# Order of the first loads in a decoder layer: identity before x, two weights before the bias columns

## The edit

The load of x and the making of the identity change places on GpSimd. On SyncE's queue Wq and Wk go first, then the seven columns, then the other weights. Wq and Wk have a semaphore each: TensorE waits for the identity alone, then for Wq before its transposes and for Wk before its own. ScalarE's scaling of one bias, and its wait for the columns, move behind the fold, and its wait for all constants is gone. The instructions themselves and what they compute stay.

```diff
+        first_weight = [sem(f"first_weight{i}") for i in range(2)]
...
         N_EARLY = 2
-        N_FIRST_DMAS = N_EARLY + len(columns)
+        N_FIRST_DMAS = len(columns)
...
         @block.sync
         def _(sp):
-            for tile, src in columns:
-                sp.dma_start(tile[:], src).then_inc(first_in, 16)
             for n, (tile, src) in enumerate(weights):
                 sp.dma_start(tile, src.rearrange("(k p) n -> p k n", p=P)).then_inc(
-                    first_in if n < N_EARLY else rest_in, 16)
+                    first_weight[n] if n < N_EARLY else rest_in, 16)
+                if n == N_EARLY - 1:
+                    for column, col_src in columns:
+                        sp.dma_start(column[:], col_src).then_inc(first_in, 16)
...
         @block.gpsimd
         def _(pool):
-            for b in range(2):
-                pool.dma_start(x_in[:, b, :, :], w["x"][b].rearrange("(t p) n -> p t n", p=P)).then_inc(
-                    x_loaded[b], 16)
-
             def after(ins):
                 ins.then_inc(consts, 1)
             nc.gpsimd.memset(ident[:], 0.0)
             nc.gpsimd.drain()
             after(nc.gpsimd.affine_select(out=ident[:], in_=ident[:], compare_op=ALU.not_equal, fill=1.0,
                                           base=0, pattern=[[-1, P]], channel_multiplier=1))
+            for b in range(2):
+                pool.dma_start(x_in[:, b, :, :], w["x"][b].rearrange("(t p) n -> p t n", p=P)).then_inc(
+                    x_loaded[b], 16)
             after(nc.gpsimd.memset(rel_k4[:], 0.0))
...
             def fold_scores():
 
-                pe.wait_ge(first_in, 16 * N_FIRST_DMAS)
+                pe.wait_ge(first_weight[0], 16)
                 turn_weight("TQ", w_q)
+                pe.wait_ge(first_weight[1], 16)
                 turn_weight("TK", w_k)
...
-            pe.wait_ge(consts, N_CONSTS)
+            pe.wait_ge(consts, 1)
             fold_scores()
             rounds(round_)
...
+            fold_scores()
             act.wait_ge(first_in, 16 * N_FIRST_DMAS)
-            act.wait_ge(consts, N_CONSTS)
             nc.scalar.mul(cb_qs[:], cb_q[:], XSCALE)
             self_wait(act)
-            fold_scores()
             act.wait_ge(f_emptied, f_job("U") + 1)
             rounds(round_)
```

## What the kernel has to compute

```python
# x: (16, 256, 512)
x = x + attn(_layernorm(x), Wq, bq, Wk, bk, Wv, bv, Wo, bo)
x = x + xattn(_layernorm(x), ctx, ctx, mask, wq, bq, wk, bk, wv, bv, wo, bo, rel_k, rel_v)
x = x + ffn(_layernorm(x), Wq, keys, W_in, W_out, in_a, in_b, out_a, out_b)

def attn(x, Wq, bq, Wk, bk, Wv, bv, Wo, bo):
    Q, K, V = x @ Wq + bq, x @ Wk + bk, x @ Wv + bv
    raw = einsum('bqd,bkd->bqk', Q, K) * scale
    # softmax of raw (causal), of Q on K averaged over 4, and of the 64 largest of raw, each times V
    return (w_attn + c_attn + s_attn) / 3.0 @ Wo + bo
```

## Where the time went without the edit

| | |
|---|---|
| median of 3 runs | 2598.54 us |
| profiled execution | 2598.18 us, span 2596.4 us |
| PE busy | 2411.5 us (93%) |
| DVE busy | 2037.2 us (78%) |
| ACT busy | 1128.8 us (43%) |
| POOL busy | 1080.3 us (42%) |
| 0 to 14.8 us | PE busy 0.00 us, DMA share 0.76, 257 GB/s |
| 1500 to 2596.4 us | PE busy 1043.79 us, DVE busy 1072.86 us, DMA share 0.96 |

### Its profile

How to read it: one execution, slowest core, us unless ns; L and a number is a source line. 1 busy time by engine, 2 the same in 40 slices (tenths; PEclk the granted TensorE clock), 3 DMA queues, 4 the chain that set the end, 5 groups by cost and what they waited for, 6 DMA issues and landing times. The chain is left out here.

```text
span 2596.4 us, 40787 instructions
## 1 busy us (share of the span) xinstructions
PE 2411.5 (93%) x12856; PEld 1333.4 (51%) x12856; DVE 2037.2 (78%) x5965; ACT 1128.8 (43%) x2617; POOL 1080.3 (42%) x1564
## 2 busy tenths in 40 slices
PE   6889999999999999999988799999999999999985
PEld 4456655656566656665645344444444444444432
DVE  0466766777676776777664489999999999999997
ACT  1256666666666666666666221222222222222221
POOL 1133333333333333333332345555555555555552
PEclk9999999999999999999989899999999999999998
DMA  3034545444544545454446599999999999999996
GB/s 110 15 115 128 163 145 143 128 144 143 150 135 134 160 134 151 119 145 148 148 139 198 208 370 379 383 382 384 384 387 389 390 385 381 385 383 383 385 375 260
DMA packets 292741, 622.47 MB, mean 240 GB/s; under 512 B 162352, under 2 KB 163376, under 8 KB 292528
## 3 DMA queue, kind: packets, MB, share of 16 engines
q0 software_dynamic: 83968, 438.34, 44.4%
q1 hardware_dynamic: 174768, 80.85, 11.6%
q10 hardware_dynamic: 33792, 100.67, 11.3%
HBM read 577.80 MB, written 142.61 MB: 277 GB/s over the span
## 5 line engine op out<-in xcount | busy, mean ns | idle before, releaser
L1186 DVE CUSTOM_DVE_ANT_0 scores<-s_bank,added 128x512 f32<-128x512 f32 x512 | 350.2, 687 | 230.3 <-PE s_bank L661 185.4
L1501 PE MATMUL l_bank<-fold,xn_tf 128*128 128x512 f32 x992 | 435.5, 592 | 0.0
L996 ACT ACTIVATE probs<-scores,nmx 128x512 f32<-128x512 f32 x512 | 373.2, 729 | 129.4 <-DVE nmx L1186 125.4
L1479 POOL DMA_INDIRECT out_rows<-rows_out,rows_now x256 | 271.4, 1060 | 355.3 <-PE out_ps L1547 286.7
L1002 ACT COPY prob_t<-t_bank 128x512 f32<-128x512 f32 x512 | 299.3, 585 | 226.6 <-PE t_bank L671 226.1
L593 POOL TENSOR_TENSOR added<-mask_add,band 128x136 f32<-128x136 f32 (+1 forms) x512 | 247.6, 485 | 337.4 <-DVE nmx L1186 336.5
L1470 POOL DMA_INDIRECT in_rows<-rows_in,rows_now x256 | 310.3, 1212 | 134.3 <-DVE hid L1740 66.8
L639 PE MATMUL a_bank<-fold 128*128 128x256 f32 (+1 forms) x1024 | 305.2, 442 | 20.7 <-ACT fold L917 7.0
L671 PEld LDWEIGHTS t_bank<-ident,probs 128*128 128x128 f32 x2048 | 235.9, 141 | 165.5 <-issue 107.7
L671 PE MATMUL t_bank<-ident,probs 128*128 128x128 f32 x2048 | 313.4, 279 | 5.3 <-ACT prob_t L1002 3.2
L1593 ACT COPY sims<-l_bank 128x512 f32<-128x512 f32 x124 | 72.7, 586 | 555.5 <-PE l_bank L1501 555.5
(11 more groups left out here) (193 smaller groups left out, 3509.9 us busy)
## 6 DMA issues: line engine op xcount, KB each, us to landing
rows_in<-in_in_b_dram ACTq DMA_DIRECT2D x16, 2048.0 KB, 8.7
rows_out<-in_out_a_dram ACTq DMA_DIRECT2D x16, 2048.0 KB, 9.0
rows_in<-in_in_a_dram ACTq DMA_DIRECT2D x16, 1024.0 KB, 8.1
rows_out<-in_out_b_dram ACTq DMA_DIRECT2D x16, 1024.0 KB, 5.2
rel_scratch<-rel_pad SPq DMA_DIRECT2D x16, 640.0 KB, 3.0
band<-rel_scratch SPq DMA_DIRECT2D x512, 20.0 KB, 2.3
prob_scratch<-probs SPq DMA_DIRECT2D x512, 20.0 KB, 2.6
near<-prob_scratch SPq DMA_DIRECT2D x64, 156.1 KB, 3.1
```

The costliest lines, as they stand in the source:

```text
L996: nc.scalar.activation(prob_tile(s % PSLOTS), scores[:, s % 2, :], ACT.Exp, bias=nmx[:, s:s + 1], scale=-1.0, accum_out=lsum[:, s:s + 1]). ...
L1186: nc.vector.tensor_tensor_reduce(out=scores[:, s % 2, :], in0=s_bank[s % HPT][:, 0:L], in1=added[:, s % 2, :], scale=-1.0, scalar=-NEG, op ...
L1479: nc.gpsimd.indirect_dma_start(out_rows[:, h, :], None, rows_out, bass.IndirectOffsetOnAxis(rows_now[:, odd, h:h + 1], 0)).then_inc(out_lo ...
L1501: ins = nc.tensor.matmul(l_bank[c % 2][:], xn_t[:, k, :], fold[:, k, c * BANK:(c + 1) * BANK], start=(k == 0), stop=(k == KD - 1))
```

## On the chip

Run time stayed within half a per cent, down by 0.21%.

The changed kernel takes 2594.57 us (median of 21 runs) against 2598.64 us of the kernel before (21 runs beside them); the two medians lie 4.1 us apart. The ratio over all these runs is 0.9979 with a 95% interval of 0.997 to 0.9987: 2598.64 x 0.0021 = 5.5 us faster, between 3.4 and 7.8 us. Single runs of either kernel lie as far apart as 2590.19 to 2604.42 us (before) and 2585.15 to 2596.68 us (after), so the small difference needs the many runs, and the traces are needed to see where it arises. The profiled execution of the changed kernel took 2595.07 us, with a span of 2593.3 us.

The account below looks back on a forecast made before the run. The prediction took TensorE's start, newly bound by the identity, to shift the whole chain behind it: 7 to 9 us sooner, taken as 7.5 us net, so 2598.5 - 7.5 = 2591.0 us, between 2587.8 and 2594.8.

Parts of the forecast that it names:

- the 7.5 us that the forecast took for the start: Whole kernel: net gain expected from TensorE's earlier start, 7.5 us off 2598.5 us.
- A shift of TensorE's start passes to the end: From the first fold on: work is a chain, so an earlier TensorE start should reach the first round and the end.
- TensorE starts 7 to 9 us sooner, bound by the identity: First transposes, at 14.85 us before: start 7 to 9 us sooner, with the identity, at 5.8 or 7.9 us, the new bound.
- The gap of 4.4 us: GpSimd's identity, behind its memset: if the gap follows the memset, identity at about 5.8 us; if it ends at fixed time, 7.9.
- Wq lands at 5.0 us: First weight load, weights first and x held back: lands at 0.74 + 1.6 + 2.7 = 5.0 us.
- Wk at 7.7 us, there when it is wanted: Second weight load: lands at 7.7 us, in time because the 16 transposes of Wq take 3.65 us.
- the forecast's 2.7: Weight loads at the start: Wk lands 2.7 us after Wq, taken as the price of 1 MB.
- Half a microsecond for ScalarE's table: ScalarE's 1.28 us table load, perhaps now at its first eviction: costs about half a microsecond with four banks to fill.
- x and the columns late, but harmless: Loads of x and bias columns: come at some 12 to 14 us, but nothing needs them before the fold is nearly done.

## Afterwards

### Why the time fell inside the predicted range, and which steps did not hold

**The cause.** The change let TensorE's first fold start its products 6.2 us sooner (23.52 to 17.36 us), and the kernel became 5.5 us faster (ratio 0.9979, 0.997 to 0.9987). Three parts of it were put back one at a time, and it takes all three. With x put back before the identity the products started at 21.29 us, with the bias columns put back before the weights at 21.45 us, with one common wait for both weights at 21.76 us: each keeps about 2 of the 6.2 us, and about 2 as well at the end of the fold, where VectorE goes on 2.5, 2.4 and 2.1 us sooner than before, against 6.1 in the changed kernel. Their whole times (ratios 0.9995, 0.9994 and 0.9993) can't be told from the kernel before, as each interval holds 1, and the intervals overlap that of the changed kernel by 0.0004 at most. A fourth part was never put back alone: ScalarE waits for the bias columns only behind the fold. The last column landed at 15.05 us (5.35 + 9.7), and ScalarE emptied TensorE's first bank at 7.78 us. With the wait in its old place it could not have done so before the columns were there. That is worked out from the trace and not run.

**The time: inside the range, by luck too.** The forecast was 2591.0 us, between 2587.8 and 2594.8, and the median is 2594.57 us. That is inside by 0.2 us, where single runs of the changed kernel lie 11.5 us apart. Of the 7.5 us that the forecast took for the start, 6.2 came.

**"A shift of TensorE's start passes to the end": borne out within the noise.** The table compares each kernel with the kernel before. The first four numbers are from one trace each against the same trace of the kernel before: how much sooner the fold's products start, VectorE's work near 200 and near 1300 us, and the sums of the first expert tile. Then come the granted clock from 100 to 200 us (0.98 in the kernel before) and the gain in the whole time by all runs, with its interval. A minus means later.

| kernel | products | 200 us | 1300 us | first tile | clock | whole time |
|---|---|---|---|---|---|---|
| changed | 6.2 | 3.3 | 3.4 | 3.2 | 0.91 | 5.5 (3.4 to 7.8) |
| changed, x before the identity | 2.2 | 0.2 | 0.3 | -0.5 | 0.93 | 1.3 (-0.8 to 3.6) |
| changed, columns before the weights | 2.1 | 3.5 | 3.7 | 0.8 | 0.98 | 1.6 (-0.8 to 3.9) |
| changed, one wait for both weights | 1.8 | -0.3 | -0.1 | -0.7 | 0.93 | 1.8 (-0.5 to 4.4) |
| changed, x held until Wk has landed | 9.7 | 9.8 | 9.9 | 6.5 | 0.98 | 6.5 (3.9 to 8.8) |

In the first four kernels the gain in the whole time agrees with the shift at the products. In the last it is smaller; 1.7 of its 9.7 us were second transposes that ran at the higher clock. Near 100 us the shift grows by 1.6 us in the four kernels whose clock from 80 to 100 us was 1.00, against 0.91 in the kernel before. Between 110 and 200 us it shrinks by 3.7 to 4.2 us where the clock was 0.91 or 0.93, and by at most 0.3 us where it was 0.98; from 200 to 1300 us, at 1.00 in all, it moves by at most 0.2 us. Between 1300 us and the first expert tile, near 1530 us, all five lose something, from 0.2 to 3.4 us. From 1300 to 1500 us the clock was 0.91 in the kernel before and the changed one and 0.88 to 0.90 in the others. Whether the one trace of the kernel before was lucky there, or a part of a shift is given back where the attentions end, stays open; the interval of 3.4 to 7.8 us leaves room for both.

Single runs differ by more than the effect, and mostly with the clock. The fastest of the changed kernel's 21 runs took 2585.15 us at a mean clock of 0.987, one at 0.980 took 2594.57, the slowest took 2596.68 at 0.983; the correlation of time and clock is -0.77, and -0.81 over 33 runs of the kernel before. So the average of the runs, not the pair of traces, tells the worth of the change.

**"TensorE starts 7 to 9 us sooner, bound by the identity": the number held, the bound did not.** It started 8.2 us sooner, at 6.65 us, when Wq had landed. The forecast took the identity for the new bound, at 5.8 or 7.9 us. It was ready at 1.53 us. That the number held is luck: the identity was forecast at least 4.3 us too late and Wq 1.5 us too early, and the start of 6.65 us happens to lie between 5.8 and 7.9. The gap of 4.4 us in it was neither tied to its memset nor to a fixed time: it was the drain, which waited for the two loads of x that GpSimd had issued ahead. The identity went on 0.3 us after x had landed both times this was seen (x at 7.3 us, identity at 7.62 in the kernel before; x at 11.9, identity at 12.24, with x first and the weights ahead of the columns), and with no load ahead the gap was 0.29 us. Memsets with no drain ahead of them ran while x was under way. No run left the drain out. The Trainium skill's page "PSUM — Partial Sum Buffer", under "Engine vs sequencer instructions", says that a drain waits for its engine to be wholly idle. The traces agree, and here a load on its way counted as work of the engine: 9.06 us of gap.

**"Wq lands at 5.0 us": mis-sized.** It landed at 0.74 + 5.8 = 6.5 us, and with x held back just the same (5.8 us from issue). The sum took the landing of a small load, 1.6 us, and 1 MB at the pace of a stream under way, 2.7 us, together 4.3. But the stream starts slowly, 152 GB/s in the slice from 1.5 us and some 330 in the next two, and 1.22 MB moved in the first 6 us, more than the 1.05 MB of Wq: a part of Wk went before the last of Wq.

**"Wk at 7.7 us, there when it is wanted": failed.** It landed at 12.9 us, and TensorE stood 2.73 us between the two sets of transposes. The forecast put nothing beside Wk, as it had x held back by the identity; but with the identity ready at 1.53 us x went out at 1.78 us and the context (the cross attention's other input) at 5.83, and from 6 to 13 us GpSimd's queue moved 1.57 MB of them while SyncE's moved 0.93 MB. With x, and the context behind it, held until Wk had landed, Wk took 8.1 instead of 11.7 us, landing 2.8 us behind Wq as the forecast's 2.7 had it, and TensorE went on at 11.02 instead of 13.04 us. x alone is enough: with x before the identity the context went out only at 14.89 us, and Wk still took 11.4 us. The 2.0 us of the wait are why 8.2 us of earlier start became 6.2. The Trainium skill's page "DMA: Bandwidth & Descriptors", under "Queues, rings and completion order", has each DMA engine take turns between the queues that hold work for it. By that rule an earlier issue on one queue gives no precedence over another queue; from 6 us on the trace agrees (1.57 MB of the one queue, 0.93 of the other); before it, no byte of x moved, though it had been issued at 1.78 us, and whether its queue had work for the engines by then the trace does not tell.

**"Half a microsecond for ScalarE's table": not paid.** The load, 1.28 us, ran at 0.73 us, as soon as no wait stood ahead of it.

**"x and the columns late, but harmless": held.** x landed at 10.3 and 12.0 us and the columns from 13.1 to 15.05 us, where 12 to 14 had been forecast. VectorE began with the columns at 15.07 us (14.73 before), and it still waited for the fold's last product, until 43.62 us (49.71 before).

In the sum: 8.2 us at the start, less 2.0 for Wk, gives 6.2, where 7.5 net had been forecast; the time of 2591.0 us was 3.6 us under the measured median of 2594.57 us, of which the start explains 1.3. No trace explains the other 2.3 us, which are less than the interval of the gain.

### What to carry to other kernels

When loads are put in order, count both queues: a load moved ahead on one is still slowed by whatever another engine issues in the same microseconds, so what isn't needed soon should wait for what is. Here that brought the fold's products 3.5 us forward, and the whole time did not resolve it. Do not put GpSimd's drain behind loads that it has issued, unless it is meant to wait for them. And judge the start of a fold by the last link of its chain and not by its first instruction: 8.2 us at the first instruction were 6.2 at the products.

### What was not expected of the hardware

- x, issued on GpSimd's queue at 1.78 us, moved no byte before 6 us, while 1.22 MB of the weights went through on SyncE's queue. The five other traces fit this: the first byte moved 1.6 us after the issue where SyncE's queue had only columns to move by then (issue 1.28, first byte 2.88 in the kernel before; 1.78 and 3.38 with the columns first), and 4.2 to 4.8 us after it where the weights were under way (1.28 and 6.06 with x before the identity, 9.62 and 13.80 with x held back). Why is open.
- The gap at GpSimd's drain was 4.44 us behind loads in flight, 9.06 us when the same loads were slower, and 0.29 us with no load ahead.
- The profile's column of the granted clock reads 1.00 for the kernel before from 14.80 to 27.50 us, yet its 16 transposes took 3.65 us there and 1.91 us at 64.53 us, and the interval between the weight loads of matmuls with 512 columns fell from 0.85 to 0.43 us near 27.5 us. By these times TensorE ran at the lower of its two levels at first, and the column does not show it. After its first matmul the rise came 12.7 us later in the kernel before and less than 4.4 us later with x held back, where the second set of transposes, from 11.02 us, took 1.97 us. The later line of the kernel before:

```profile
64.53 1.91 PE L821 MATMUL s_bank<-ident,ck 128*128 128x128 f32 x16
```

- One kernel's runs differ by up to 11.5 us (the changed one, 2585.15 to 2596.68 us) and 14.2 us (the one before, 2590.19 to 2604.42), two to three times the effect of the change.
